# Graph layer, one core: output bias by a TensorE product in all four banks of a group

### What is the reference?

```python
h = relu(layernorm(x))                                   # no scale or shift
m = relu(concat([h[src], edge_attr_64]) @ msg_w1 + msg_b1) @ msg_w2 + msg_b2
agg = segment_sum(m, dst, N)
u = relu(concat([h, agg]) @ upd_w1 + upd_b1)
out = x + u @ upd_w2 + upd_b2                            # upd_b2: the output bias of this change
```

### What does the change do?

The bias product now starts all four output banks of a group (twice more per group), all output products accumulate on it, and VectorE's addition to the eight tiles, its semaphore, the tile `c2_rows` and its load go.

```diff
-        c2_rows = sb("c2_rows", [P, D])
...
-        W_LOADS = 14 * 16
-
-        def plus_c2(eng, t):
-
-            n = t.shape[1]
-            return eng.tensor_tensor(out=t, in0=t, in1=c2_rows[:, :].rearrange("p (a d) -> p a d", a=1).to_broadcast([P, n, D]),
-                                     op=ALU.add)
+        W_LOADS = 13 * 16
...
-                         (c2[:, 0:D], upd_b2.partition_broadcast(3)), (c2_rows[:, :], upd_b2.partition_broadcast(P))):
+                         (c2[:, 0:D], upd_b2.partition_broadcast(3))):
...
-            def with_c2(g, r):
-
-                dve.wait_ge(s_y, (Q - 1) * g + QV)
-                dve.wait_ge(s_w, W_LOADS)
-                plus_c2(nc.vector, xin[r][:, 0:4 * QV, :]).then_inc(v_c2, 1)
...
-            with_c2(0, 0)
...
                 dve.wait_ge(p_out, Q * g + q + 1)
-                if q == 0:
-                    dve.wait_ge(v_c2, g + 1)
...
-                    with_c2(g + 1, (k + 1) % R)
                 add_out(g, k % R, 2)
...
-            def output(bank, u, biased):
+            def output(bank, u):
 
                 for c in range(4):
-                    last = mm(bank[:, c * D:(c + 1) * D], u[:, c, :], U2[:, :], start=not biased, stop=not biased or c == 3)
+                    last = mm(bank[:, c * D:(c + 1) * D], u[:, c, :], U2[:, :], start=False, stop=c == 3)
...
                 wait(pe, v_out, Q * g)
-                output(bO[0], uT[0], False).then_inc(p_out, 1)
+                bias(bO[0], g)
+                output(bO[0], uT[0]).then_inc(p_out, 1)
...
-                output(bO[1], uT[1], False).then_inc(p_out, 1)
+                bias(bO[1], g)
+                output(bO[1], uT[1]).then_inc(p_out, 1)
...
-                output(bO[0], uT[2], True).then_inc(p_out, 1)
+                output(bO[0], uT[2]).then_inc(p_out, 1)
...
-                    output(bE, ueT, True).then_inc(p_oute, 1)
+                    output(bE, ueT).then_inc(p_oute, 1)
...
-                output(bO[1], uT[3], True).then_inc(p_out, 1)
+                output(bO[1], uT[3]).then_inc(p_out, 1)
```

More of the change, by code:

```diff
@@ L55, in bass_preln_gnn @@
     R = 4
-    QV = 2
     TV = 9
@@ L186, in bass_preln_gnn @@
         s_y2, s_y3 = sem("s_y2"), sem("s_y3")
-        v_c2 = sem("v_c2")
         s_c2 = sem("s_c2")
```

### What did one profiled run look like?

The page is one execution under the profiler, slowest core; times in us unless marked ns, Lnnn a source line. Parts: engine busy times, 40 slices in busy tenths (PEclk is TensorE's granted clock), DMA queues, the critical chain, the costliest instruction groups (busy, mean ns, idle before and its releaser), DMA issues.

```text
span 835.1 us, 15380 instructions
## 1 busy us (share of the span) xinstructions
PE 754.3 (90%) x4288; PEld 558.3 (67%) x4337; DVE 708.4 (85%) x2598; ACT 638.4 (76%) x1426; POOL 615.2 (74%) x598
## 2 busy tenths in 40 slices
PE   1399999999999988998989999899999999899992
PEld 1277767777667766765767776676677767667761
DVE  4699999999898979978978997888789989789961
ACT  0388888888877867886868887788778878688870
POOL 1777777777777777777777777777777777777742
PEclk9999999999999999999999999999999999999996
DMA  5436576665666665566556656656755665576421
GB/s 188 129 122 216 174 245 210 221 228 182 233 212 196 224 223 189 191 228 220 185 175 238 234 192 227 217 183 212 244 184 186 242 223 184 203 239 210 174 114 55
DMA packets 75204, 165.99 MB, mean 199 GB/s; under 512 B 39361, under 2 KB 46796, under 8 KB 62708
## 3 DMA queue, kind: packets, MB, share of 16 engines
q1 hardware_dynamic: 54558, 128.46, 43.3%
q0 software_dynamic: 18816, 36.12, 15.1%
q10 hardware_dynamic: 1750, 0.46, 0.2%
HBM read 90.58 MB, written 76.86 MB: 200 GB/s over the span
## 4 chain that ended last, share of the span: by engine, by line
POOL 51%; issue 27%; PE 13%; DMA 4%; DVE 2%; ACT 1%; POOLq 0%; DVEq 0%; SPq 0%
POOL out_dram L396 19%; POOL xd L391 18%; POOL xs L391 14%; PE bO L882 3%; PE bP L870 3%; PE bT L861 2%; DMA xd<-in_x_dram,in_idx 2%; PE bM L926 1%; PE bP L912 1%; DMA flat<-in_dst_dram 1%; PE bE L882 1%; DMA out_dram<-xin 1%; PE bP L915 1%; PE bM L928 1%; DVE st L561 1%
## 5 line engine op out<-in xcount | busy, mean ns | idle before, releaser
L391 POOL DMA_INDIRECT xd<-in_x_dram,in_idx x196 | 217.4, 1109 | 59.7 <-issue 59.7
L391 POOL DMA_INDIRECT xs<-in_x_dram,in_idx x196 | 196.5, 1003 | 75.1 <-issue 58.8
L396 POOL DMA_INDIRECT out_dram<-xd,row_idx x192 | 196.3, 1022 | 68.3 <-issue 57.5
L882 PEld LDWEIGHTS bO<-U,uT 128*128 128x128 f32 x1568 | 200.7, 194 | 26.0 <-issue 24.0
L882 PE MATMUL bO<-U,uT 128*128 128x128 f32 x1568 | 209.4, 277 | 0.0
L870 PE MATMUL bP<-hT,U1a 128*128 128x512 f32 x392 | 203.7, 601 | 0.0
L453 ACT ACTIVATE y<-xin,shift,rstd 128x128 f32<-128x128 f32 x343 | 158.4, 491 | 0.0
L561 DVE BATCH_NORM_STATS2 st<-xin 128x6 f32<-128x128 f32 x784 | 156.1, 282 | 0.0
L777 DVE TENSOR_TENSOR xin<-bO,xin 128x512 f32<-128x512 f32 x196 | 134.4, 686 | 21.2 <-PE bO L882 20.9
L861 PE MATMUL bT<-ident,y 128*128 128x128 f32 x784 | 121.2, 278 | 32.2 <-ACT y L453 31.1
L501 ACT ACTIVATE uT<-bP,c 128x512 f32<-128x512 f32 x196 | 133.4, 681 | 20.9 <-PE bP L870 20.9
(11 more groups left out here) (106 smaller groups left out, 927.1 us busy)
## 6 DMA issues: line engine op xcount, KB each, us to landing
xin<-in_x_dram SPq DMA_DIRECT2D x49, 1024.0 KB
out_dram<-xin SPq DMA_DIRECT2D x48, 1024.0 KB, 4.2
erow_dram<-xd SPq DMA_DIRECT2D x48, 256.0 KB
mask<-mask_dram SPq DMA_DIRECT2D x49, 128.0 KB
ea<-in_edge_attr_dram SPq DMA_DIRECT2D x49, 128.0 KB
xs<-in_x_dram,in_idx POOLq DMA_INDIRECT x196
xd<-in_x_dram,in_idx POOLq DMA_INDIRECT x196
out_dram<-xd,row_idx POOLq DMA_INDIRECT x192
```

The lines of the kernel that those rows point to most:

```text
L391: pool.indirect_dma_start(t[:, c, :], None, x, bass.IndirectOffsetOnAxis(in_idx[:, g, n, c:c + 1], 0)).then_inc(s_src[g % R], 16)
L396: pool.indirect_dma_start(out, bass.IndirectOffsetOnAxis(table[:, g, c:c + 1], 0), xd[g % R][:, c, :], None, bounds_check=NODES - 1, oob_i ...
L882: last = mm(bank[:, c * D:(c + 1) * D], u[:, c, :], U2[:, :], start=not biased, stop=not biased or c == 3)
```

### What were the times without the change?

| | |
|---|---|
| time, median of 3 runs | 838.06 us (835.86 to 842.51) |
| the profiled execution | 837.04 us; its span 835.1 us |
| TensorE products busy | 754.3 us, 90% of the span |
| VectorE busy | 708.4 us, 85% |
| ScalarE busy | 638.4 us, 76% |
| GpSimd busy | 615.2 us, 74%, 598 instructions |
| granted TensorE clock, mean | 0.986 |
| the chain that ended last | GpSimd 51%, issue 27%, TensorE 13%, DMA 4% |
| bias addition of VectorE (L233) | x49, 1,222 ns each, 59.9 us |
| VectorE idle before the statistics of `xs` | 52.2 us, ended by the DMA of the `xd` gather |

### What was predicted before the run?

With the collision gone, TensorE's floor of 15.62 us per group was to bind, against 15.85 us: 0.23 us times 48, 11 us less, about 2 us kept by imperfect overlap. So 838 - 9 = 829 us, 8 in 10 between 820 and 842.

### What happened to the run time?

The kernel now needs 2.6% less time.

The changed kernel takes 815.34 us (median of 4 runs, 815.04 to 816.35) against 837.14 us (835.86 to 842.51): a ratio of 0.974, 95% interval 0.971 to 0.977.

What follows compares the result with a forecast made beforehand.

Steps and rivals of the forecast that it cites:

- GpSimd is dense and, TensorE being as dense, 0.67 us per group is lost to something other than TensorE: Per group: GpSimd idles only for issue, TensorE needs 15.18 us, yet VectorE's additions lie 15.85 us apart.
- The addition is what makes GpSimd slow: GpSimd's xd gathers: VectorE's addition costs them 25 to 30 us; without it GpSimd could finish a group in about 15.3 us.
- The removal is the gain, the products are its price: Whole change: ending the collision frees GpSimd; two more bias products per group add 0.44 us on TensorE.
- TensorE's floor becomes 15.18 + 0.44 = 15.62 us: TensorE per group: two more products at 0.22 us each; this floor binds before GpSimd, 11 us less over 48 periods.
- Imperfect overlap keeps about 2 us: Between the engines: about 2 us of the 11 us gain is lost, leaving 9 us.
- The strongest way to the other side is that the lost time stays, 859 us: TensorE waiting for normalisation: 0.67 us per group stays, products add 21 us; slower by over 1% given 0.12.

### Why the direction was right and the size wrong

The main cause. In the kernel before, TensorE's group lasted 15.08 us, and GpSimd needs about 15.3 us for its twelve indirect DMAs. VectorE's bias addition (1.22 us, two inputs in SBUF) held a DMA instruction that started during it, the longer the earlier in it the DMA started, a gather up to 1.86 us instead of 0.94 us, and the two engines locked in the worst position: eleven DMAs and one hold fill 15.08 us. GpSimd works ahead: it had started 23 of these DMAs when VectorE ran its scan of the first group, and groups begin to wait when this lead is down to 13 or 14, so about ten are spare. At one lost per group they were gone after ten groups, and from there on groups took 16.12 us on average, as statistics, normalisation and so TensorE waited for gathered rows: VectorE 52.2 us in all, against 4.4 us in the changed kernel. The change lifts this, and a TensorE group of 15.46 us sets the pace in every group: 48 x (15.90 - 15.46) = 21.1 us of the 21.8 us measured. Either half of it lifts it. With the addition left out and no product added the kernel took 797.3 us; with the products added and the addition kept, 816.3 us. With no bias product added and only one overwritten product of 512 columns added per group, a kernel that has strictly more to do, it took 807.5 us against 838.2 us.

Two steps of the prediction failed: it took the removal for the gain and the products for a price to be subtracted, and it put TensorE's floor at 15.62 us where it is 15.46 us. Step by step:

- "GpSimd is dense and, TensorE being as dense, 0.67 us per group is lost to something other than TensorE": right on the whole kernel, but not the same thing in every group. In the first ten TensorE set the pace, 15.1 us each, while GpSimd used up its lead; only then did GpSimd set it. The exact figure is 15.90 - 15.08 = 0.82 us per group, by the 48 periods between VectorE's scans and by TensorE's own starts.
- "The addition is what makes GpSimd slow": right, and shown. With row statistics of about the same VectorE time in its place, and no product, the kernel took 797.9 us, the same as with nothing in its place. The forecast put 25 to 30 us of the `xd` gathers' time down to the addition; with it left out they took 186.5 instead of 217.4 us, 30.9 us less, and all GpSimd's work 42.0 us less. GpSimd's twelve DMAs then took about 15.3 us, as forecast. In the timelines a gather that starts 0.18, 0.45 or 0.87 us into the addition takes 1.86, 1.59 or 1.19 us. All three end 2.04 to 2.06 us after the addition began, which is the addition's 1.22 us and 0.83 us more; one that starts 1.04 us into it takes 0.99 us, which is hardly more than the 0.94 us of one that meets nothing. By the Trainium skill, "SBUF — State Buffer", section "Who interferes with whom", a tensor_tensor of VectorE with both inputs in SBUF contends with GpSimd instructions that read SBUF, while one with at most one SBUF input and in no 2-port mode does not. The traces agree: the indirect DMAs, whose index lists lie in SBUF, are held by the addition, while VectorE's 1.28 us scan and its additions from PSUM, with one SBUF input each, leave the DMAs that meet them at 0.94 to 1.03 us. The same section says, of VectorE's 2-port modes, that whoever issues first gets the shared pair of ports for the whole instruction. The addition did not behave so: the 49 take 1.204 to 1.230 us even where a GpSimd DMA had started 0.3 us before, and only GpSimd was held.
- "The removal is the gain, the products are its price": this step failed as a mechanism. The gain and the price don't add up. The removal alone gives 41 us (797.3 us against 838.1 us), the products alone give 22 us (816.3 us), and both together give 22 us. The products cost 18 us only where GpSimd keeps up; in the kernel before they would have been worth having without the removal.
- "TensorE's floor becomes 15.18 + 0.44 = 15.62 us": this is the term of the sum that was mis-sized most, and the largest part of the error. I took 15.18 us from the distance of two VectorE additions, which wander; TensorE's bias product started at 400.63 and again at 415.71 us, 15.08 us. The two products added 0.38 us, not 0.44 us: each moved the next product by 0.22 us as forecast, but one spacing elsewhere in the group is 0.86 us where it was 0.91 us. The floor measured is 15.46 us: 0.16 x 48 = 7.7 us of the error. The same wandering additions gave 15.85 us for the period before, where the scans give 15.90 us: 2.8 us more by the first and last starts.
- "Imperfect overlap keeps about 2 us": nothing was kept. All periods are 15.46 or 15.47 us. Rounding apart, 7.7 + 2.8 + 2 us make up the 12 us between the forecast gain of 9 us and the measured periods' 21.1 us.
- "The strongest way to the other side is that the lost time stays, 859 us": it did not happen. The lost time hung on GpSimd's lead, and the changed kernel keeps it at 21 DMAs until its last two groups.

The clock played a part only in the kernel before. TensorE's granted clock in four stretches of it (the number before the last two of a row; the columns before it are busy us of TensorE's products, its weight loads, VectorE, ScalarE and GpSimd):

```profile
315.30:318.70 3.40, 3.38 (x24) 2.86 (x25) 3.19 (x13) 2.73 (x6) 2.65 (x3) 1.00 0.43 90
...
425.00:429.00 4.00, 1.07 (x3) 0.19 (x1) 3.35 (x16) 0.39 (x2) 3.09 (x4) 1.00 0.73 293
429.00:431.00 2.00, 1.73 (x10) 1.73 (x11) 1.79 (x6) 1.63 (x4) 1.39 (x3) 0.65 0.14 33
431.00:433.00 2.00, 2.00 (x7) 1.33 (x7) 2.00 (x9) 1.69 (x5) 1.60 (x2) 0.50 0.83 160
```

```profile
315.32 0.66 PE L861 MATMUL bT<-ident,y 128*128 128x128 f32 x4 [3.13 <-ACT y L453]
...
429.27 0.85 PE L861 MATMUL bT<-ident,y 128*128 128x128 f32 x4 [3.19 <-ACT y L453]
429.91 1.92 PE L882 MATMUL bO<-U,uT 128*128 128x128 f32 x8
```

After 3.19 us without a product the clock fell from 2.4 to 1.2 GHz for 3.4 us, and eight products that take 1.06 us took 1.92 us. Four groups of the kernel before took 18.4 to 18.5 us, each with a gap of 3.1 to 3.3 us. In three of them the clock fell so, and the group behind took 16.8 us; in the fourth, after 3.13 us without a product, it stayed whole, and the group behind took 15.13 us. That is 1.65 us for each fall, 5 us in all at most, since GpSimd went on in that time and its lead was then up to one DMA longer. After shorter gaps, of 1.1 to 2.1 us, the clock stayed whole. The changed kernel has no such gap.

Why the lock sits where it does can be worked out: a held gather ends 2.04 us after the addition began, wherever it had started, the next DMA starts 0.30 us later, and ten DMAs after that, 12.92 us in the groups looked at, one starts 0.19 us into the next addition, which comes 15.08 us after the first. What stays open is whether the kernel before could be cured by moving the addition in VectorE's order, which was not tried.

### What carries over to other kernels?

Where two engines run at nearly the same pace with a buffer between them, compare the first groups with the later ones before you believe an average: a lead that is being used up looks like full speed until it is gone. Count the lead in the trace, and take the floor of an engine from the starts of its own instructions in successive groups. A kernel whose fastest engine outruns the one that feeds it can become faster by work added to the fast one, but the better cure here was to take away what holds the slow one: the addition left out, 797.3 us, against 815.3 us, shows what a bias that costs neither would be worth.

### What did the runs show of the hardware that I had not expected?

- A GpSimd gather that starts while VectorE's addition of two SBUF operands runs ends 2.02 to 2.09 us after the addition's start, whenever it started (224 gathers in five traces): 0.18 us in, 1.86 us; 0.87 us in, 1.19 us; 1.04 us in, 0.99 us. One that starts 0.24 us before it takes 0.97 us, though most of it lies beside the addition. The exception is the first group: there one gather that had started 0.07 to 0.73 us before the addition was held too, 2.77 us in the kernel before. Why is not shown.
- Two engines that did not wait for each other locked in phase: in the kernel before the held DMA started 0.18 to 0.23 us into the addition in 33 of 49 groups, and eleven DMAs fitted into 15.08 us.
- One overwritten product of 0.22 us per group took 30.7 us off the kernel.
